# Two cross-attention layers on eight cores: layer 1's 32 heads of 100 rows as 25 tiles of 128 rows

## The chip, the cores and the metric

The kernel runs on the eight cores of one Trainium2 chip, one item of the batch on each, and the cores exchange nothing. The time of a run is the device time of the slowest core, in microseconds. All lengths and starts below are microseconds on core 2, the slowest of the profiled execution, unless they are marked ns. TensorE is PE in the profile (PEld: its weight loads), VectorE DVE, ScalarE ACT, GpSimd POOL, SyncE SP.

## What is computed

Layer 0 has 16 heads of 32 over 100 queries and 361 context tokens, with a layer norm on the context; its output is added to x through a gate. Layer 1 has 32 query heads of 16 in 8 key groups of four (grouped-query attention), and ends in a residual and a layer norm:

```python
# layer 1, for one item: hidden (100, 512), encoder (361, 512)
q = (hidden @ Wq + bq).reshape(100, 8, 4, 16)      # 8 key groups of 4 heads
k = (encoder @ Wk + bk).reshape(361, 8, 16)        # one key head per group
v = (encoder @ Wv + bv).reshape(361, 8, 16)
scores = einsum('lkgd,skd->kgls', q, k) / sqrt(16) + mask   # mask (100, 361)
attn = softmax(scores, axis=-1)
out = einsum('kgls,skd->lkgd', attn, v).reshape(100, 512) @ Wo + bo
x = out + hidden
return (x - mean(x)) * rsqrt(var(x) + 1e-6) * gamma + beta
```

Everything is fp32 to the outside. The scores need near-fp32 accuracy, which the kernel gets from fp32r values split in a high and a low part.

## The kernel before

Each engine has its own program, written out by hand, and they meet at semaphores; an engine that waits holds back all that is behind it in its program. Layer 0 runs until about 56, and the keys and values of layer 1 are made in its course.

**Layer 1's queries.** `queries1(g)` (L525) makes the queries of the g-th head of all eight key groups, 128 rows (key group and dimension) by 100 columns, for g from 0 to 3. VectorE adds the bias (`query1`, L838). For key group 0 ScalarE makes a masked high part (`first_hi`, L711) and VectorE a masked low part (`first_lo`, L842), both per g, and the scores of group 0 are three passes over these and the split keys (L330). All other groups use a stack: 48 rows of queries (high, high, low) against 48 rows of keys (high, low, high), so that one matmul does the three products (L551). The stacks of key groups 1 and 2 (`NEAR1`) are built without a DMA, by two matmuls with picking matrices (`near1`, L554) and one copy (`copy_near`, L233, on VectorE for the first and ScalarE for the second). The others go through DRAM by DMA (L313, L316).

**The loop.** `for s in range(SLOTS1)` stands in every engine's program. Slot s issues the score of head s on TensorE into one of four PSUM banks (`SCORES`), after the exponential of head s-4. VectorE then adds the mask and takes the row's extreme (`mask_and_max`, L733), ScalarE takes the exponential with the row sum (`exp`, L641). In the same slot TensorE transposes the probabilities of head s-3 in three matmuls against the identity (`turn`, L385), and ScalarE or VectorE copies them out (`copy_turned`, L248 and L631; ScalarE two of five, chosen by `evacuator`). In its program ScalarE has the slot's copy ahead of its exponential, VectorE the slot's maximum ahead of its copy. Groups of four matmuls of values by probabilities (L579) with 200 columns each, two heads of the same key group, are put into every second slot from slot 12. The four write to different groups of 32 output partitions.

**The rest.** The row sums are inverted on VectorE (L743), widened on GpSimd (`expand1`, L261), transposed on TensorE (L391, `scale1`) and copied by ScalarE. `page1` (L859) multiplies them into the output on VectorE, once for key groups 0 to 3 within the loop and once at the end. The output projection (`output1`, L597) is four fp32 matmuls of 512 columns: two in slots 25 and 26, two at the end. Four matmuls put the residual into the output bank (`residual1`, L589) in slot 7. GpSimd negates the mask between steps of layer 0 (L910) and makes x1boT, the residual with its bias (L951).

Of the kernel before, what the change touches and what calls it, by code (L numbers as in the profile page):

```python
# [17 lines left out]
ALU = mybir.AluOpType  # L18
# [16 lines left out]
NEAR1 = (1, 2)  # L35
# [7 lines left out]
for _name, _n in (("ident", P), ("heads0", HC), ("heads1", KV1), ("gamma0", NC), ("beta0", NC), ("gate", 1), ("bq1", G1),  # L43
                  ("bk1", 1), ("bo1", NC), ("bv1", P)):
    COLS[_name] = slice(COLS_N, COLS_N + _n)
    COLS_N += _n
# [4 lines left out]
UNITS = H0 + H1  # L51
# [4 lines left out]
def evacuator(u):  # L56

    return "act" if (u % 2 if u < H0 else (u - H0) % 5 in (0, 2)) else "dve"
# [9 lines left out]
PAGE1 = H1 // 2  # L68
SLOTS1 = H1 + LAG_T
SLOT_SCALE1 = (PAGE1 + 5, SLOTS1 - 1)  # L70


def slots1():
    jobs = []
    for s in range(SLOTS1):
        if 0 <= s - LAG_T < H1:
            jobs.append((s, ("head", H0 + s - LAG_T)))
# [6 lines left out]
PIECES1 = ((0, 8), (8, 8), (16, 8), (24, 4), (28, 4))  # L84
# [20 lines left out]
def layers_kernel(nc, ctx_d, cols_d, xT_d, wq0_d, wk0_d, mask0_d, wv0_d, ctxT_d, wk1_d, wv1_d, rows_d, wo0_d, wq1_d,  # L105
                  mask1_d, wo1_d, out_d):
    ctx = ExitStack()
    with ctx:
# [7 lines left out]
        SCORES, TURN = banks[0:4], banks[4:6]  # L116
# [5 lines left out]
        NEAR1_BANKS = {NEAR1[0]: OUT, NEAR1[1]: FILL_B}  # L122
# [12 lines left out]
        mask0, mask1_raw, mask1 = sb("mask0", [P, TK]), sb("mask1_raw", [P, TK]), sb("mask1", [P, TK])  # L135
# [9 lines left out]
        nmax, den, rinv = sb("nmax", [P, UNITS]), sb("den", [P, UNITS]), sb("rinv", [P, UNITS])  # L145
        rden = sb("rden", [P, 2, P])
        scaleT = sb("scaleT", [P, 2, TQ])
        probsT0 = sb("probsT0", [P, NT0, KT, TQ])
# [15 lines left out]
        probsT1 = sb("probsT1", [P, 4, KT, G1, TQ], F32, layer1_stack)  # L164
        x1boT = sb("x1boT", [P, NC, TQ], F32, layer1_stack)
        outT1 = sb("outT1", [P, 2, 2, TQ], F32, layer1_stack)
# [42 lines left out]
        q_parked, q1_stacked = sem("q_parked"), sem("q1_stacked")  # L209
# [16 lines left out]
        def probsT1_of(h):  # L226
            return probsT1[0:KP, h // G1 % 4, :, h % G1, :]
# [5 lines left out]
        def copy_near(eng, copy, kv):  # L233

            eng.wait_ge(near1_done, kv - NEAR1[0] + 1)
# [3 lines left out]
        def copy_turned(eng, copy, n, u, name):  # L239

            eng.wait_ge(turned, n + 1)
            if u < H0:
                out = probsT0_of(u)
            else:
                if u - H0 >= 4 * G1:
                    eng.wait_ge(pv1_done, (u - H0) // (2 * G1) - 1)
                out = probsT1_of(u - H0)
            copy(out, turn_bank(n)[0:KP, 0:KT * TQ].rearrange("p (t q) -> p t q", t=KT)).then_inc(out_of_turn[name], 1)  # L248
# [8 lines left out]
        def expand1(eng, first, n):  # L257

            e, j = first % PAGE1 // 8, first % 8 // 2
            for i in range(2):  # L260
                ins = eng.tensor_copy(  # L261
# [783 lines left out]
```

## Time and profile before

| | |
|---|---|
| three runs | 102.47, 103.98 (median), 112.11 us |
| profiled execution | 103.32 us; its span on the slowest core 101.5 (the cores: 98.5 to 101.5) |
| mean granted clock of core 2 | 0.972 |
| busy: TensorE matmuls / ScalarE / VectorE / GpSimd | 88.5 / 49.2 / 57.1 / 18.2 us |
| layer 1, first score (L330) to last output matmul | 59.42 to 95.98 us |
| one reciprocal, one widening on VectorE, one `page1` near the end | 0.18, 0.27, 0.37 us |
| longest idle time of TensorE's matmuls in layer 1 | 0.77 us, ahead of the first output matmul |
| TensorE's wait for wq of layer 0, ending at 17.19 | 0.73 us |
| DMA engines busy, 28 to 30.5 / 30.5 to 35.5 us | 70% / under 10% |

How to read it: a core's program is one stream for each engine, so a slot of the loop costs what its slowest engine takes, if enough work is queued between the engines, and a whole round through them if it is not. TensorE's busy time contains waits inside its pipeline; the chain of waits gives what an instruction adds.

### The profile page before, as it was taken

The numbers are of one execution on the slowest core, as the hardware profiler recorded it, in microseconds if no ns is written. First come the engines' busy times: TensorE is split into PE (matmuls) and PEld (weight loads), VectorE is DVE, ScalarE is ACT, GpSimd is POOL, SyncE is SP. The second block draws the span as 40 slices with busy tenths as digits, with TensorE's granted clock in tenths as the row PEclk, the third lists the DMA queues.
The fourth block names the chain that finished last, engine by engine and source line by source line (L and its number), as shares of the span: only waits on it lengthen the run. The fifth ranks groups of instructions, "written<-read, shape, count | busy, mean of one in ns | idle before, by whom it ended". The sixth has DMA issues, their size and how long they took to land.

```text
span 101.5 us, 2025 instructions; the slowest of 8 cores (98.5 to 101.5 us)
## 1 busy us (share of the span) xinstructions
PE 88.5 (87%) x686; PEld 69.5 (68%) x686; DVE 57.1 (56%) x190; ACT 49.2 (48%) x146; POOL 18.2 (18%) x36
## 2 busy tenths in 40 slices
PE   3996977998999999999999997999999869998700
PEld 3994856967578986868889894887677546666200
DVE  0000998702693833838421469889998774973170
ACT  5000118001896634959520037899989792862000
POOL 7500372000086921022000300001001010000020
PEclk9999999589999999999999999999999999999995
DMA  1899899999970040799392000480000000000002
GB/s 21 265 198 303 216 191 391 239 193 368 408 284 18 0 146 0 131 169 400 148 172 46 0 0 0 161 151 7 0 0 0 0 6 3 3 0 6 0 0 81
DMA packets 4308, 12.00 MB, mean 118 GB/s; under 512 B 610, under 2 KB 2102, under 8 KB 3866
## 3 DMA queue, kind: packets, MB, share of 16 engines
q1 hardware_dynamic: 4298, 11.87, 41.7%
q8 instruction: 6, 0.10, 0.4%
q14 instruction: 4, 0.03, 0.1%
HBM read 10.34 MB, written 0.99 MB: 112 GB/s over the span
## 4 chain that ended last, share of the span: by engine, by line
PE 64%; issue 12%; DMA 11%; SPq 5%; DVE 4%; POOLq 1%; POOL 0%; ACT 0%; DVEq 0%
PE bank L330 14%; PE bank L385 13%; DMA wq<-in_wq 11%; PE bank L337 5%; PE bank L346 5%; PE bank L551 5%; SPq L272 5%; PE bank L529 4%; PE bank L468 3%; PE bank L579 3%; PE bank L437 3%; PE bank L451 2%; PE bank L597 2%; DVE probsT L248 1%; PE bank L561 1%
## 5 line engine op out<-in xcount | busy, mean ns | idle before, releaser
L641 ACT ACTIVATE probs<-bank,nmax 100x361 f32<-100x361 f32 x48 | 26.6, 562 | 5.8 <-DVE nmax L733 5.3
L733 DVE CUSTOM_DVE_ANT_0 bank<-bank,mask 100x361 f32<-100x361 f32 x48 | 24.9, 550 | 5.4 <-PE bank L551 3.6
L385 PEld LDWEIGHTS bank<-cols,probs 100*121 100x121 f32 x144 | 20.1, 184 | 4.8 <-issue 2.7
L385 PE MATMUL bank<-cols,probs 100*121 100x100 f32 x144 | 22.0, 270 | 0.8 <-DVE probsT L248 0.6
L248 DVE COPY probsT<-bank 121x300 f32<-121x300 f32 x27 | 12.5, 466 | 6.7 <-PE bank L385 6.7
L551 PE MATMUL bank<-k_stack,q_stack 96*100 96x362 f32 x28 | 11.7, 418 | 0.0
L631 ACT ACTIVATE probsT<-bank 121x300 f32<-121x300 f32 x21 | 8.8, 419 | 2.8 <-PE bank L385 2.6
L641 ACT ACTIVATION_READ_ACCUMULATOR probs<-bank,nmax 100x1 f32 x48 | 9.5, 199 | 0.0
L763 DVE BATCH_NORM_STATS2 stats<-ctx_tok 121x6 f32<-121x512 f32 x3 | 2.1, 686 | 10.2 <-DMA ctx_tok<-in_ctx 10.2
L398 PE MATMUL bank<-v 128*128 128x128 f32 x28 | 6.1, 414 | 1.5 <-POOL v L912 1.5
L231 POOL TENSOR_TENSOR wv_lo<-wv,wv_hi 128x1024 fp32r<-128x1024 f32 x2 | 4.7, 2368 | 13.2 <-ACT wv_hi L631 13.2
L579 PE MATMUL bank<-probsT,v 121*32 121x200 f32 (+1 forms) x102 | 7.0, 333 | 0.0
L398 PEld LDWEIGHTS bank<-v 128*128 128x128 f32 x28 | 5.9, 324 | 1.5 <-POOL v L912 1.5
L261 POOL COPY rden<-rinv 100x64 f32<-100x64 f32 (+1 forms) x8 | 1.6, 231 | 29.5 <-DVE rinv L743 29.5
L733 DVE DVE_READ_ACCUMULATOR2_ANT nmax<- 100x1 f32 x48 | 6.8, 141 | 0.0
L551 PEld LDWEIGHTS bank<-k_stack,q_stack 96*100 96x100 f32 x28 | 4.6, 166 | 3.1 <-issue 2.8
L337 PE MATMUL bank<-xT,wq 128*128 128x100 f32 x32 | 5.4, 341 | 0.7 <-DMA wq<-in_wq 0.7
L337 PEld LDWEIGHTS bank<-xT,wq 128*128 128x128 f32 x32 | 5.2, 252 | 1.2 <-issue 0.9
L346 PE MATMUL bank<-aT,wk 128*128 128x362 f32 x16 | 5.5, 488 | 0.0
L906 POOL TENSOR_TENSOR rstd<-moments,nhalf 121x1 f32<-121x1 f32 (+1 forms) x4 | 2.5, 636 | 16.5 <-DVE moments L758 16.5
L597 PE MATMUL bank<-wo,outT 128*100 128x512 f32 x8 | 4.1, 609 | 1.3 <-DVE outT L859 1.3
L739 DVE COPY kT<-bank 128x362 f32<-128x362 f32 x4 | 2.1, 534 | 5.5 <-PE bank L346 3.7
(96 smaller groups left out, 135.0 us busy)
## 6 DMA issues: line engine op xcount, KB each, us to landing
wo<-in_wo SPq DMA_DIRECT2D x2, 1024.0 KB, 14.2
wq<-in_wq SPq DMA_DIRECT2D x2, 512.0 KB, 11.1
wv<-in_wv SPq DMA_DIRECT2D x2, 512.0 KB, 16.5
wq<-in_wq SPq DMA_DIRECT2D x1, 1024.0 KB, 20.1
ctx_tok<-in_ctx SPq DMA_DIRECT2D x3, 256.0 KB, 8.1
wk<-in_wk SPq DMA_DIRECT2D x1, 768.0 KB, 13.3
ctxT<-in_ctxT SPq DMA_DIRECT2D x1, 728.0 KB, 7.1
k_stack<-k_park SPq DMA_DIRECT2D x3, 181.0 KB, 5.2
```

The source lines that it names most:

```text
L248: copy(out, turn_bank(n)[0:KP, 0:KT * TQ].rearrange("p (t q) -> p t q", t=KT)).then_inc(out_of_turn[name], 1)
L330: ins = nc.tensor.matmul(out, l, r, start=(i == 0), stop=(i == n - 1))
L337: ins = nc.tensor.matmul(Q0_BANK[:, o * TQ:(o + 1) * TQ], wq0[:, c, o * P:(o + 1) * P], xT[:, c, :], start=(c == 0 and o == 0), stop=(c == ...
L346: ins = nc.tensor.matmul(K0_BANKS[c][:, 0:KN], wk0[:, c, i, :], aT[:, i, 0:KN], start=(i == 0), stop=(i == NC - 1))
L385: ins = nc.tensor.transpose(turn_bank(n)[0:KP, t * TQ:(t + 1) * TQ], probs[0:TQ, i % NPROBS, t * KP:(t + 1) * KP], ident[0:TQ, 0:TQ])
L398: nc.tensor.matmul(FILL_A[:, 0:P], zeros[:, 0:P], zeros[:, 0:P], start=True, stop=True)
L551: ins = nc.tensor.matmul(bank, q1_stack[:, kv, g, :], k1_stack[:, kv, :], start=True, stop=True)
L579: ins = nc.tensor.matmul(OUT[32 * j:32 * (j + 1), column:column + n * TQ], v1[0:KP, t, kv, :], probsT1[0:KP, kv % 4, t, g:g + n, :], start ...
L597: ins = nc.tensor.matmul(FILL_B[0:TQ, :], outT1[:, page, i, :], wo1[:, 2 * page + i, :], start=False, stop=(page == 1 and i == 1), skip_gr ...
L631: return nc.scalar.activation(out, in_, ACT.Identity, **affine)
L641: nc.scalar.activation(probs[0:TQ, u % NPROBS, 0:TK], bank[0:TQ, 0:TK], ACT.Exp, bias=nmax[0:TQ, u:u + 1], scale=-1.0, accum_out=den[0:TQ, ...
L733: nc.vector.tensor_tensor_reduce(out=bank[0:TQ, 0:TK], in0=bank[0:TQ, 0:TK], in1=mask[0:TQ, :], scale=scale, scalar=F32_MAX, op0=ALU.add, ...
```

## The change

Layer 1's 4 x 100 query columns of a key group are cut in three tiles of 128, and the 16 columns left over in each of the eight groups form one tile more (`TAIL`): 25 tiles for 32 heads. Its masked queries are made on GpSimd, from products of the fourth heads' last 16 rows with a mask by key group. A slot handles one tile: score, maximum, exponential and transposes have 128 rows, the copy 384 columns for 300. Key groups 2, 4 and 6 get their stacks without a DMA, the odd groups by DMA. The order of the tiles puts key groups 0, 2, 4, 6 first, in slots 0 to 12, and the odd ones in slots 13 to 24. The score banks are three, as the fourth holds the second part of the output. Values by probabilities are done in sets of one column tile of four key groups (twelve matmuls of 128 columns), the tail's in 24 matmuls of 16. The first output product waits for the last exponential, and the first two output matmuls stand in slots 25 and 26, after the last score. The sharing of the copies is one to one. The mask comes as 128 rows for each of four kinds of tile, in place of 100 rows.

```diff
-NEAR1 = (1, 2)
+NEAR1 = (2, 4, 6)
...
-    return "act" if (u % 2 if u < H0 else (u - H0) % 5 in (0, 2)) else "dve"
+    return "act" if (u % 2 if u < H0 else (u - H0) % 2 == 0) else "dve"
...
+TAIL = "tail"
+ROWS1 = G1 * TQ
+OVER = ROWS1 - 3 * P
+TILES1 = ((0, 0), (0, 1), (0, 2), TAIL, (2, 0), (2, 1), (4, 0), (4, 1), (6, 0), (6, 1), (2, 2), (4, 2), (6, 2),
+          *((kv, i) for i in range(3) for kv in (1, 3, 5, 7)))
+SLOT_OF = {tile: s for s, tile in enumerate(TILES1)}
+N1 = len(TILES1)
+UNITS = H0 + N1
+SLOTS1 = N1 + LAG_T
+SLOT_SCALE1 = (SLOTS1 - 4, SLOTS1 - 1)
...
+SETS1 = ((TAIL,), *(tuple((kv, i) for kv in (0, 2, 4, 6)) for i in range(3)),
+         *(tuple((kv, i) for kv in (1, 3, 5, 7)) for i in range(3)))
+SLOT_SET1 = {9: 0, 13: 1, 15: 2, 17: 3, 21: 4, 24: 5}
+SET_A, SET_B = 6, 7
...
-PIECES1 = ((0, 8), (8, 8), (16, 8), (24, 4), (28, 4))
+PIECES1 = ((3, slice(0, 1), 3), (2, slice(0, KV1, 2), 12), (0, slice(0, KV1), 16), (1, slice(0, KV1), 20),
+           (2, slice(1, KV1, 2), 24))
+SLOT_PIECE1 = {5: 0, 14: 1, 18: 2, 22: 3, N1: 4}
...
-        SCORES, TURN = banks[0:4], banks[4:6]
+        SCORES, SCORES1, TURN = banks[0:4], banks[0:3], banks[4:6]
...
+        NEAR1_BANKS = {NEAR1[0]: OUT, NEAR1[1]: FILL_B, NEAR1[2]: FILL_A}
+        OUT1 = [OUT, FILL_A]
...
+                if u - H0 >= NPROBST1:
+                    eng.wait_ge(pv1_done, set_of(TILES1[u - H0 - NPROBST1]) + 1)
+                out, width = probsT1_of(u - H0), P
+            copy(out, turn_bank(n)[0:KP, 0:KT * width].rearrange("p (t q) -> p t q", t=KT)).then_inc(out_of_turn[name], 1)
...
-            far = slice(NEAR1[-1] + 1, KV1)
+            far = slice(1, KV1, 2)
...
+                elif i == 0:
+                    for half in range(2):
+                        ins = nc.tensor.transpose(turn_bank(n)[:, half * P:(half + 1) * P], rden1[:, half, :], ident)
                 else:
-                    for half in range(2):
-                        ins = nc.tensor.transpose(turn_bank(n)[:, half * TQ:(half + 1) * TQ], rden[0:TQ, half, :], ident[0:TQ, 0:TQ])
+                    nc.tensor.matmul(turn_bank(n)[:, P:P + OVER], rden1[:, 3, :], cols[:, COLS["place1"]], start=True, stop=True)
+                    ins = nc.tensor.transpose(turn_bank(n)[:, 0:P], rden1[:, 2, :], ident)
...
+                pe.wait_ge(exped, max(H0, H0 + s + 1 - len(SCORES1)))
+                if TILES1[s] == TAIL:
+                    pe.wait_ge(q1_tail_ready, 2)
+                    ins = three_pass(bank, lambda i: [q[:, :, :].rearrange("p k r -> p (k r)") for q in (q1_tail_hi, q1_tail_lo)],
                                      lambda i: (k1_hi[:, :], k1_lo[:, :]), 1)
...
+                    kv, i = TILES1[s]
+                    place = slice(i * P, (i + 1) * P)
+                    if kv < SPREAD1:
+                        pe.wait_ge(q1_first_ready, i + 2)
+                        ins = three_pass(bank, lambda _: [q[:, kv, :, :].rearrange("p g q -> p (g q)")[:, place]
+                                                          for q in (q1_wide_hi, q1_wide_lo)],
+                                         lambda _: (k1_hi[:, :], k1_lo[:, :]), 1)
...
+                        if (kv, i) == (NEAR1[0], 0):
+                            pe.wait_ge(k1_stacked, 3 * 16)
+                            pe.wait_ge(q1_zero, 2 * 16)
+                        if kv in NEAR1:
+                            pe.wait_ge(near1_ready[kv], 1)
+                        if (kv, i) == (1, 0):
+                            pe.wait_ge(q1_stacked, 3 * 16)
+                        ins = nc.tensor.matmul(bank, q1_stack[:, kv, :, :].rearrange("r g q -> r (g q)")[:, place], k1_stack[:, kv, :],
+                                               start=True, stop=True)
                 ins.then_inc(scored, 1)
...
+            def values_by_probs1(n, kvs=range(KV1)):
+
+
+                tiles = [tile for tile in SETS1[n] if tile == TAIL or tile[0] in kvs]
+                for tile in tiles:
+                    wait_copied(pe, TURN_OF["head", H0 + SLOT_OF[tile]])
+                for t in range(KT):
+                    for tile in tiles:
+                        probs_t = probsT1_of(SLOT_OF[tile])[:, t, :]
+                        if tile == TAIL:
+                            for kv in range(KV1):
+                                j = kv // 2
+                                ins = nc.tensor.matmul(OUT1[1][32 * j:32 * (j + 1), P:P + OVER], v1[0:KP, t, kv, :],
+                                                       probs_t[:, kv * OVER:(kv + 1) * OVER], start=(kv % 2 == 0 and t == 0),
+                                                       stop=(kv % 2 == 1 and t == KT - 1), skip_group_check=True)
+                        else:
+                            kv, i = tile
+                            j, e = kv // 2, kv % 2
+                            ins = nc.tensor.matmul(OUT1[i // 2][32 * j:32 * (j + 1), i % 2 * P:(i % 2 + 1) * P], v1[0:KP, t, kv, :],
+                                                   probs_t, start=(n == 1 and t == 0), stop=(e == 1 and t == KT - 1),
+                                                   skip_group_check=True)
+                if SETS1[n][-1] == tiles[-1]:
...
+                if g % 2 == 0:
+                    pe.wait_ge(page1_ready, g // 2 + 1)
+                ins = nc.tensor.matmul(FILL_B[0:TQ, :], outT1[:, g * TQ:(g + 1) * TQ], wo1[:, g, :],
+                                       start=False, stop=(g == G1 - 1), skip_group_check=True)
...
+                if s in NEAR1:
+                    near1(s)
                 for n, job in turns_of(1, s):
+                    if job == ("scale1", 1):
+                        values_by_probs1(6, (1, 3, 5))
                     turn(n, job)
-                m, step = divmod(s - 12, 2 * G1)
-                t = step // 2
-                if 0 <= m < 3 and step % 2 == 0 and t < KT:
-                    values_by_probs1([(2 * m + i, g, 2) for g in (0, 2) for i in (0, 1)], (t,), t == KT - 1)
-                if s == 7:
+                if s in SLOT_SET1:
+                    values_by_probs1(SLOT_SET1[s])
+                if s == 10:
                     residual1()
-                if s in (SLOT_SCALE1[0] + 4, SLOT_SCALE1[0] + 5):
-                    output1(0, s - SLOT_SCALE1[0] - 4)
-                if H1 <= s < H1 + KT:
-                    values_by_probs1([(KV1 - 2, 0, 2), (KV1 - 2, 2, 2)], (s - H1,))
-            values_by_probs1([(KV1 - 1, 0, 2), (KV1 - 1, 2, 1)], range(KT))
-            values_by_probs1([(KV1 - 1, 3, 1)], range(KT), True)
-            output1(1, 0)
-            output1(1, 1)
+                if s in (SLOTS1 - 3, SLOTS1 - 2):
+                    output1(s - (SLOTS1 - 3))
+            values_by_probs1(6, (7,))
+            output1(2)
+            output1(3)
...
+                        part = slice(0, 2 * P) if i == 0 else slice(2 * P, ROWS1)
+                        copy(scaleT1[:, part], turn_bank(n)[:, 0:part.stop - part.start]).then_inc(out_of_turn["act"], 1)
...
+            first_lo(G1 - 2)
...
+                dve.wait_ge(pv1_done, (SET_A, SET_B)[page])
+                nc.vector.tensor_tensor(outT1[:, part], OUT1[page][:, 0:part.stop - part.start], scaleT1[:, part], ALU.mult) \
+                    .then_inc(page1_ready, 1)
+
+            def invert1(piece):
+                i, kvs, last = PIECES1[piece]
+                dve.wait_ge(exped, H0 + last + 1)
+                nc.vector.reciprocal(rinv1[:, i, kvs], den1[:, i, kvs]).then_inc(inverted1, 1)
...
                 if s == 0:
                     query1(G1 - 1)
-                    first_lo(G1 - 2)
-                if s == 1:
                     first_lo(G1 - 1)
-                if s == NEAR1[0] + 1:
-                    copy_near(dve, nc.vector.tensor_copy, NEAR1[0])
                 if s == 1:
                     dve.wait_ge(q1_hi_ready, 1)
                     minus(nc.vector, q1_lo[:, :, :], q1[:, :, :], q1_hi[:, :, :]).then_inc(q1_lo_ready, 1)
+                if s in (NEAR1[0], NEAR1[2]):
+                    copy_near(dve, nc.vector.tensor_copy, s)
...
+                if s in SLOT_PIECE1:
+                    invert1(SLOT_PIECE1[s])
+                if s == N1:
                     dve.wait_ge(inverted1, len(PIECES1))
-                    expand1(nc.vector, *PIECES1[-1]).then_inc(expanded1_last, 1)
-                if s == SLOT_SCALE1[0] + 4:
+                    expand1(nc.vector, len(PIECES1) - 1).then_inc(expanded1_last, 1)
                     page1(0)
             page1(1)
...
-                if g == 0:
-                    pool.wait_ge(loaded["mask1"], 16)
-                    times(mask1[0:TQ, :], mask1_raw[0:TQ, :], -1.0).then_inc(mask1_ready, 1)
...
+            pool.wait_ge(loaded["mask1"], 16)
+            times(mask1[:, :, :], mask1[:, :, :], -1.0).then_inc(mask1_ready, 1)
...
+            over = slice(TQ - OVER, TQ)
+            for part, tail, ready in ((q1_hi, q1_tail_hi, q1_hi_ready), (q1_lo, q1_tail_lo, q1_lo_ready)):
+                pool.wait_ge(ready, 1)
+                nc.gpsimd.tensor_tensor(
+                    tail[:, :, :], cols[:, COLS["heads1"]].rearrange("p (k o) -> p k o", o=1).to_broadcast([P, KV1, OVER]),
+                    part[:, G1 - 1, over].bitcast(F32).rearrange("p (o r) -> p o r", o=1).to_broadcast([P, KV1, OVER]), ALU.mult) \
+                    .then_inc(q1_tail_ready, 1)
...
+            "mask1": np.ascontiguousarray(a["mask_Bx1xSxS2_ff0"][b, 0][mask_rows].reshape(4, P, TK).transpose(1, 0, 2)),
```

The same edits in `exp`, `mask_and_max`, `turn` and `copy_turned` give 128 rows to layer 1 and 100 to layer 0, `expand1` and the reciprocals go by column tile, and the rows of the output weights follow the queries' order.

## Rows read from the trace of the kernel before

**Rows 1.** Windows of layer 1: stretch, its length, busy time (instructions) of each engine, clock.
```profile
70.30:75.22 4.92, 4.92 (x50) 3.51 (x48) 4.58 (x19) 4.74 (x16) 0.06 (x1) 1.00 0.00 0
...
80.80:88.72 7.92, 7.15 (x60) 4.71 (x58) 5.78 (x22) 5.18 (x17) 0.48 (x3) 1.00 0.02 4
```

**Rows 2.** Timeline, layer 1's start: start, duration, engine, line, operation; releaser in brackets.
```profile
59.42 0.16 PEld L330 LDWEIGHTS bank<-k_hi,q_wide_hi 128*100 128x100 f32 x1
...
59.89 0.31 DVE L845 SCALAR_TENSOR_TENSOR q_wide_lo<-q,cols,q_wide_hi 128x100 fp32r<-128x100 f32 x1
...
64.44 0.17 PEld L551 LDWEIGHTS bank<-k_stack,q_stack 96*100 96x100 f32 x1
```

**Rows 3.** Timeline, from the last score to the last output matmul.
```profile
88.72 0.16 PEld L551 LDWEIGHTS bank<-k_stack,q_stack 96*100 96x100 f32 x1 [0.32 <-issue]
...
89.16 0.54 DVE L733 CUSTOM_DVE_ANT_0 bank<-bank,mask 100x361 f32<-100x361 f32 x1
...
89.62 0.84 DVE L248 COPY probsT<-bank 121x300 f32<-121x300 f32 x2
...
89.80 0.56 ACT L641 ACTIVATE probs<-bank,nmax 100x361 f32<-100x361 f32 x1
...
94.02 1.96 PE L597 MATMUL bank<-wo,outT 128*100 128x512 f32 x4 [0.56 <-DVE outT L859]
```

**Rows 4.** Chain that ended last, in order of time: start, share of time, what.
```profile
49.77 1.17 PE bank L451 x48
...
64.03 0.36 PE bank L561 x2
...
67.28 0.88 PE bank L589 x8
...
72.77 0.48 PE bank L579 x8
73.25 0.34 PE bank L551
73.58 0.30 PE bank L385 x3
73.88 0.17 PE bank L551
...
84.94 0.86 PE bank L597 x2
```

**Rows 5.** Timeline, ScalarE between two exponentials, and a score that waits for one.
```profile
66.20 0.41 ACT L631 ACTIVATE probsT<-bank 121x300 f32<-121x300 f32 x1
...
66.50 0.56 ACT L641 ACTIVATE probs<-bank,nmax 100x361 f32<-100x361 f32 x1
...
67.04 0.56 ACT L641 ACTIVATE probs<-bank,nmax 100x361 f32<-100x361 f32 x1
...
83.00 0.56 ACT L641 ACTIVATE probs<-bank,nmax 100x361 f32<-100x361 f32 x1
...
83.88 0.17 PEld L551 LDWEIGHTS bank<-k_stack,q_stack 96*100 96x100 f32 x1 [0.26 <-ACT probs L641]
```

**Rows 6.** Groups by form, 57 to 101.5 us: busy us, mean ns, idle before.
```profile
L248 DVE COPY probsT<-bank 121x300 f32<-121x300 f32 x19 | 8.8, 466 | 1.4 <-PE bank L385 1.4
...
L631 ACT ACTIVATE probsT<-bank 121x300 f32<-121x300 f32 x13 | 5.4, 416 | 1.8 <-PE bank L385 1.7
...
L236 DVE CAST q_stack<-bank 48x400 fp32r<-48x400 f32 x1 | 0.6, 567 | 0.2 <-PE bank L561 0.2
...
L631 ACT ACTIVATE q_stack<-bank 48x400 fp32r<-48x400 f32 x1 | 0.5, 499 | 0.3 <-PE bank L561 0.3
```

**Rows 7.** Groups by form of GpSimd, whole run.
```profile
L951 POOL TENSOR_TENSOR x1boT<-x1T,cols 128x400 f32<-128x400 f32 x1 | 0.9, 855 | 10.8 <-DVE x1T L834 10.8
...
L910 POOL TENSOR_SCALAR mask<-mask_raw 100x361 f32<-100x361 f32 x1 | 0.5, 500 | 0.0
```

**Rows 8.** TensorE's granted clock in 40 slices of 2.54 us, tenths of full speed.
```profile
PEclk9999999589999999999999999999999999999995
```

More of the change, by code:

```diff
@@ L65, with set_of @@
 Q_ROWS = 3 * DH1
-PAGE1 = H1 // 2
-SLOTS1 = H1 + LAG_T
-SLOT_SCALE1 = (PAGE1 + 5, SLOTS1 - 1)
+TAIL = "tail"
[8 more added lines that the diff above has]
+SLOT_SCALE1 = (SLOTS1 - 4, SLOTS1 - 1)
+NPROBST1 = 16
+SETS1 = ((TAIL,), *(tuple((kv, i) for kv in (0, 2, 4, 6)) for i in range(3)),
+         *(tuple((kv, i) for kv in (1, 3, 5, 7)) for i in range(3)))
+SLOT_SET1 = {9: 0, 13: 1, 15: 2, 17: 3, 21: 4, 24: 5}
+SET_A, SET_B = 6, 7
+def set_of(tile):
+    return next(n for n, tiles in enumerate(SETS1) if tile in tiles)
 def slots1():
@@ L373, in turn @@
                 elif i == 0:
-                    pe.wait_ge(expanded1, sum(first < PAGE1 for first, _ in PIECES1))
+                    pe.wait_ge(expanded1, len(PIECES1) - 1)
                 else:
-                    pe.wait_ge(expanded1, len(PIECES1) - 1)
                     pe.wait_ge(expanded1_last, 1)
@@ L560, in near1 @@
                 for part, q in enumerate((q1_hi, q1_lo)):
-                    ins = nc.tensor.matmul(NEAR1_BANKS[kv][0:3 * DH1, 0:G1 * TQ], picks[:, kv - NEAR1[0], part, :],
+                    ins = nc.tensor.matmul(NEAR1_BANKS[kv][0:3 * DH1, 0:G1 * TQ], picks[:, NEAR1.index(kv), part, :],
                                            q[:, :, :].rearrange("p g q -> p (g q)"), start=(part == 0), stop=(part == 1))
                 ins.then_inc(near1_done, 1)
-            def values_by_probs1(parts, tiles, done=False):
-                for kv, g, n in parts:
-                    for h in range(kv * G1 + g, kv * G1 + g + n):
-                        wait_copied(pe, TURN_OF["head", H0 + h])
-                if parts[0][0] == 4:
-                    pe.wait_ge(page1_ready, 1)
-                for t in tiles:
-                    for kv, g, n in parts:
-                        page, e, j = kv // 4, kv // 2 % 2, 2 * (kv % 2) + g // 2
-                        column = (2 * page + g % 2) * TQ
-                        ins = nc.tensor.matmul(OUT[32 * j:32 * (j + 1), column:column + n * TQ], v1[0:KP, t, kv, :],
-                                               probsT1[0:KP, kv % 4, t, g:g + n, :],
-                                               start=(e == 0 and t == 0), stop=(e == 1 and t == KT - 1), skip_group_check=True)
-                if done:
@@ L729, in _, with mask_and_max @@
         def _(dve):
-            def mask_and_max(u, bank, mask, scale):
+            def mask_and_max(u, rows_n, bank, mask, scale):
                 dve.wait_ge(scored, u + 1)
-                nc.vector.tensor_tensor_reduce(out=bank[0:TQ, 0:TK], in0=bank[0:TQ, 0:TK], in1=mask[0:TQ, :], scale=scale,
+                nc.vector.tensor_tensor_reduce(out=bank[0:rows_n, 0:TK], in0=bank[0:rows_n, 0:TK], in1=mask, scale=scale,
                                                scalar=F32_MAX, op0=ALU.add, op1=ALU.min,
-                                               accum_out=nmax[0:TQ, u:u + 1]).then_inc(maxed, 1)
+                                               accum_out=nmax[0:rows_n, u:u + 1]).then_inc(maxed, 1)
             def keys0(c):
```

144 lines of the change are left out of this document (59 added, 85 removed).

## The prediction

> **What bounds the kernel now.** I read the windows of layer 1's loop first, then the chain of waits, then single instructions in order of time. The loop's first score on the stacked queries (slot 4) starts at 64.44 us and its last at 88.72 [rows 1 to 3]: 28 heads, 27 steps, 24.3 us, 0.90 us a slot. In the six slots from 70.30 to 75.22 TensorE is busy for the whole 4.92 us, while VectorE has 4.58 and ScalarE 4.74 [rows 1]. So TensorE sets the pace there, and the other two stand 5% behind it: a gain on TensorE alone would soon end at them. From 80.80 to 88.72 the same engine is busy 7.15 of 7.92, and VectorE and ScalarE only 5.78 and 5.18: here the first half of the output projection stands in the loop.
>
> The chain gives TensorE's slot. A stacked score takes 0.17 us and three transposes 0.30, and after every second head a group of four matmuls of the values takes 0.48 and makes the next score 0.34 instead of 0.17 [rows 4]. That is 0.47 a slot and 0.65 a group.
>
> **The other engines' slot.** On ScalarE one exponential follows another after 0.54 us and a copy after 0.30 [rows 5]. On VectorE the maximum holds the engine for 0.46 and a copy for 0.38 (two in 0.84, the second 0.46 long) [rows 3]. Their rows are free-dimension work: a copy of 48 partitions by 400 takes 499 ns on ScalarE and 567 on VectorE, one of 121 by 300 takes 416 and 466 [rows 6], so partitions don't enter, and 100 to 128 rows costs the exponential and the maximum nothing. The copy of transposed probabilities grows from 300 to 384 elements. By those slopes (0.83 and 1.01 ns an element) that is 0.07 and 0.085 us. Copies are shared half and half after the change: ScalarE needs 0.54 + 0.37/2 = 0.725 us a slot, VectorE 0.46 + 0.47/2 = 0.695.
>
> **TensorE after, slots 4 to 23 (20 slots).** The score stays at 0.17. A transpose streams 128 columns of the identity for 100: between nothing and 0.30 x 1.28 = 0.38 for three. I take 0.38, as the stream is the part that grows, and a slot is 0.55: 11.0 us. A set of values is three groups of four matmuls with 128 columns. Layer 0 does six groups of 100 columns in 1.17 us [rows 4], 0.195 each, so 0.25 at 128; with the 0.17 that the next score loses, 0.92 a set (bounds: 3 x 0.195 = 0.6 without the loss, and three groups at 0.65 x 128/200, 1.25). Four sets lie in these slots: 3.7. The set of the tail tile has 24 matmuls of 16 columns, 48 records. Nothing of 16 columns is in the trace: 1.17 us is what 48 records take at 100 columns, and 16% of that, 0.19, is the other end; I take 0.6. Two more pairs that build stacks without a DMA cost 0.36 each, the residual 0.88 [rows 4]. Sum 11.0 + 3.7 + 0.6 + 0.7 + 0.9 = 16.9 us. The Trainium skill (TensorE: Matmul & The Clock Gate, section "Wait — 56ns, not 53.3ns?") says that matmuls never start closer than about 25 ns, however narrow. By that the tail set would take 48 x 25 = 1.2 us, an estimate, and the forecast rise by at most 0.6; the layer-0 row has 24 ns a record at 100 columns, which neither proves nor breaks it.
>
> **Why the loop takes longer than TensorE's sum.** The change leaves three score banks. One bank's round is 0.44 from score to maximum, 0.64 to the exponential [rows 3], 0.88 to the next score that waited for it [rows 5]: 1.96 us. Over three banks that is 0.65 a slot, against 0.49 over four. It is below ScalarE's 0.725, so plain slots run at ScalarE's pace and TensorE idles 0.17 in each: 20 x 0.725 = 14.5. But little can be queued ahead. Two slots with a set need 2 x 0.55 + 0.92 = 2.0 on TensorE against 1.45 on ScalarE, so each of the four sets adds 0.55: 2.2. The residual at slot 10 adds 0.5 in the same way, the tail set 0.3. Slots 4 to 8 also build the stacks of key groups 4 and 6 just ahead of their use: the score of slot 6 waits for TensorE's pair, the exponential of slot 4 and a 0.50 copy on ScalarE behind it, that of slot 8 for a 0.57 copy on VectorE. I get 0.8 and 0.4 for these. Loop: 14.5 + 2.2 + 0.5 + 0.3 + 1.2 = 18.7 us, between 16.9 (all buffered) and 22.3 (each round of three banks also waits behind a copy of 0.47 on VectorE and one of 0.37 on ScalarE: 2.8/3 = 0.92 a slot, plus 2.2 for the sets, 1.2 for the stacks and 0.5 for the residual). Before: 24.3. **Gain 5.6**, 2.0 to 7.4. Check of the method on the stretch 70.30 to 75.22: 6 x 0.47 + 3 x 0.65 = 4.8 against 4.92.
>
> **Start.** The first tile's 128 columns span two quarter groups, so its score needs the second masked low part, ready at 59.89 + 0.31 = 60.20, where the score before began at 59.42 [rows 2]: +0.9. After it the maximum of slot 1 stands behind the low part of the fourth group on VectorE, the pair for key group 2 behind the low part of all queries, and slot 3 is the tail tile, which needs two products on GpSimd. x1boT has 400 elements in 855 ns [rows 7], so one of 128 takes about 0.3. They run beside the pair on TensorE. Slot 4 starts at about 65.6 for 64.44: **+1.2** (0.9 to 1.6).
>
> **End.** Counted from the last score (T). Before, T is 88.72 and the output projection ends at 94.02 + 1.96 = 95.98 [rows 3]: 7.3 us. After, ScalarE copies the first scale ahead of the last exponential, which starts at T + 1.8 for T + 1.1, and ends at 2.5. Only then do reciprocal, expansion and the first product run on VectorE (0.4 and 0.4), and TensorE, with set 5 and one head's transposes done at 2.1, idles until 3.4. Then 0.86 for one output matmul [rows 4], a head's transposes 0.4, 0.86 again, the last head 0.4 and its copy 0.5: 6.5. The last key group's values use a single column group, 3 x 2 x 0.107 = 0.64 plus 0.3 to drain, behind the scale's transposes: 7.9. Product 0.5, two outputs 1.96: T + 10.3. So **+3.0**; bounds +1.9 (no idle of TensorE at 2.1) and +3.3. The two output matmuls that before delayed the loop are thus not saved, only moved to where VectorE's last steps hold them.
>
> **Elsewhere.** The mask is 128 x 4 x 361 and its negation moves behind the picks on GpSimd, at about 46 us. One of 361 took 500 ns [rows 7]; four times that is 2.0, ending before 49, and its cover lasts to the first maximum at 60; gone, it would cost all that it is late. Its load is 0.6 MB more, last in the queue, and the DMA engines stand idle from about 30 to 35 us before; it is needed at 46. The stacks of the odd key groups come by DMA for slot 13 instead of slot 12, about 73 us; covered. SyncE issues as many DMAs as before. Zero for all, and layer 0's stages are untouched.
>
> **Sum** against the profiled execution, 103.3 us (span 101.5 and 1.8 around it; 0.7 below the median of 103.98): 103.3 + 1.2 - 5.6 + 3.0 = **101.9 us**, 1.4% less.
>
> **Rivals.**
> (a) *All buffered*: queues even the sets out, TensorE is never idle in the loop (16.9), start +0.9, end +2.4 as the last exponential isn't held. For it: between 70.30 and 75.22 it was never idle. Against: three banks for four. 103.3 - 7.4 + 0.9 + 2.4 = 99.2.
> (b) *Three banks decide*: it ends slower. Place: each score waits for the exponential three slots back. Price 0.92 a slot. It decides once a round is over 3 x 0.725 = 2.2 us, and it is 1.96 before any queueing, so two copies in the way suffice. 103.3 + 1.2 - 2.0 + 3.0 = 105.5.
> (c) *The clock falls* in the end's 1.3 us of idling, longer than any idle of TensorE in layer 1 before. The clock row has 5 and 8 tenths in the eighth and ninth slice, about 18 to 23 us, after a wait of 0.73 us for a weight, and full clock through all of layer 1 [rows 8]; at 1.2 GHz four output matmuls of 0.86 and the last groups cost twice: +4, 105.9. The Trainium skill (same page, "What's actually happening") has idling as what throttles to half rate, which speaks against moving work into this gap; the trace has gaps of 0.8 in layer 1 without a fall.
> (d) *Nothing lost*: 25 tiles for 32 at the old 0.90 and the old ends, 103.3 - 6.3 = 97.0. Against: two output matmuls move out of those 0.90.
>
> **Chances.** Forecast 0.50, its own range 100.4 to 103.2; (a) 0.30; (b) 0.10; (c) 0.05; (d) 0.05. Something like 2% can be told from no change: below 101.25 is faster, above 105.4 slower. A fifth of the forecast's share lies under 101.25: faster 0.30 + 0.05 + 0.08 = 0.43. Of (b) and (c) 0.12 ends above 105.4. Within 0.45. The range reaches into (a) and most of the way to (b): 98.8 to 104.9.
>
> **What would show it.** Right: slot 4 about 6.2 us after the first old start (65.6 on this core's scale); scores about 0.73 apart in slots without a set, 1.3 after one; scores waiting for exponentials in the list of waits, where now they hardly do; ScalarE over 90% busy in plain slots; an idle of about 1.3 us on TensorE before the first output matmul, waiting for VectorE's product; 10.3 us from last score to last output. Wrong: TensorE busy throughout slots 13 to 24 (a); 0.9 a slot without sets (b); a granted clock under 1 ahead of the last output (c); transposes at 0.30 or far over 0.38; the maximum or exponential longer on 128 rows than the 0.46 and 0.54 here. Late masks or stacks would show as one long wait at the first maximum or at slot 13.

## The result and the profile after

Over 22 runs of each on the same chips, the medians are 111.09 us before and 109.36 us after. In 12 of the 22 runs after, two or more cores ran at a granted clock near 0.83 and the run took over 109 us, and 13 of the 22 before took over 110 us; every comparison below uses the other runs and, in a profile, the cores outside that state. By these the changed kernel is 1.2% faster: the ratio is 0.9881, with a 95% interval from 0.9836 to 0.9926, and their times lie from 101.3 to 102.7 us, before from 102.5 to 104.0. That is clear of noise, but below the 2% from which the prediction wanted to speak of faster. The profiled execution took 103.09 us, with a span of 101.3 on core 6.

Layer 1 has the same length on every such core, to 0.03 us, so its stages tell more than the times of the slowest core. **Start** is from the first query matmul (L529; L559 after) to the first stacked score (slot 4), **loop** from there to the last score, **end** to the end of the last output matmul:

| us | start | loop | end | sum |
|---|---|---|---|---|
| before | 7.72 | 24.28 | 7.27 | 39.3 |
| after | 8.85 | 18.69 | 10.64 | 38.2 |
| difference | +1.1 | -5.6 | +3.4 | -1.1 |
| forecast | +1.2 | -5.6 | +3.0 | -1.4 |

Behind the last output matmul the slowest core takes 5.5 us in both kernels.

The windows of the three stages, core 6 of the kernel after, the first one 0.02 us short (stretch, length, busy time and instructions of TensorE, its weight loads, VectorE, ScalarE and GpSimd, granted clock, DMA share, GB/s):

```profile
57.60:66.43 8.83, 7.05 (x49) 6.01 (x50) 5.30 (x18) 3.78 (x11) 1.67 (x3) 1.00 0.06 21
66.43:85.12 18.69, 17.63 (x239) 14.86 (x238) 15.23 (x54) 15.54 (x49) 0.91 (x3) 1.00 0.12 30
85.12:95.76 10.64, 9.30 (x77) 5.28 (x75) 3.56 (x14) 3.83 (x11) 0.30 (x1) 1.00 0.01 2
```

TensorE is busy for 94% of the loop, ScalarE for 83%, VectorE for 81%: TensorE is the busiest, as it was before [rows 1], but it doesn't bound every slot, as is seen below. In the end the other two are busy for a third of the time, and each engine waits in turn.

The groups by form that answer to [rows 6], and those of the transposes and the tail tile's values (busy us, mean ns, idle before):

```profile
L686 ACT ACTIVATE probs<-bank,nmax 128x361 f32<-128x361 f32 x25 | 14.0, 563 | 4.9 <-DVE nmax L776 4.9
L776 DVE CUSTOM_DVE_ANT_0 bank<-bank,mask 128x361 f32<-128x361 f32 x25 | 13.1, 539 | 3.9 <-PE bank L588 3.4 <-PE bank L357 0.6
L275 DVE COPY probsT<-bank 121x384 f32<-121x384 f32 x12 | 6.6, 552 | 1.7 <-PE bank L412 1.6
L670 ACT ACTIVATE probsT<-bank 121x384 f32<-121x384 f32 x13 | 6.3, 487 | 3.9 <-PE bank L412 3.9
L615 PE MATMUL bank<-probsT,v 121*32 121x16 f32 x48 | 0.7, 186 | 0.0
```

The exponential takes 563 ns on 128 rows, the maximum 539; on 100 rows they took 561 and 543. So a row more costs nothing, and seven of each are saved. The copies of 384 elements take 552 and 487 ns where the slopes gave 551 and 486.

The chain of waits through slots 13 to 18 of the kernel after (start, share, what), to be read beside [rows 4]:

```profile
75.32 0.56 PE bank L412 x3
75.88 0.79 PE bank L621 x24
76.67 0.36 PE bank L588
77.03 0.33 PE bank L412 x3
77.36 0.17 PE bank L588
77.53 0.33 PE bank L412 x3
77.86 0.79 PE bank L621 x24
78.65 0.37 PE bank L588
```

A score still takes 0.17 us, three transposes 0.33 (forecast 0.38), a set 0.79 and the next score 0.20 more (0.99 for a forecast of 0.92). Two slots with one set take 1.98, all of it TensorE's.

The timeline where the loop does not go at that pace, slots 5 and 6:

```profile
67.29 0.19 PEld L588 LDWEIGHTS bank<-k_stack,q_stack 96*128 96x128 f32 x1
...
68.19 0.49 ACT L670 ACTIVATE q_stack<-bank 48x400 fp32r<-48x400 f32 x1
...
68.80 0.19 PEld L588 LDWEIGHTS bank<-k_stack,q_stack 96*128 96x128 f32 x1 [0.94 <-ACT probs L686]
...
68.83 0.40 PE L588 MATMUL bank<-k_stack,q_stack 96*128 96x362 f32 x1 [0.77 <-ACT q_stack L670]
```

Slot 6 is the first use of key group 4, and its score comes 1.51 us after slot 5's. Its matmul idles 0.77 us for the stack's copy, which ends at 68.68. Slot 8's score, the first use of key group 6, comes 0.75 us after slot 7's, right behind VectorE's copy of that stack: 0.25 more than TensorE's own 0.50.

The timeline of the end, which answers to [rows 3]:

```profile
85.12 0.19 PEld L588 LDWEIGHTS bank<-k_stack,q_stack 96*128 96x128 f32 x1
...
87.14 0.56 ACT L686 ACTIVATE probs<-bank,nmax 128x361 f32<-128x361 f32 x1
...
87.54 0.59 PE L412 MATMUL bank<-cols,probs 128*121 128x128 f32 x3
...
87.82 0.18 DVE L910 RECIPROCAL rinv<-den 128x4 f32<-128x4 f32 x1 [0.70 <-ACT probs L686]
88.03 0.20 DVE L292 COPY rden<-rinv 128x64 f32<-128x64 f32 x1
88.14 0.42 DVE L904 TENSOR_TENSOR outT<-bank,scaleT 128x256 f32<-128x256 f32 x1
...
88.70 1.07 PE L639 MATMUL bank<-wo,outT 128*100 128x512 f32 x2 [0.57 <-DVE outT L904]
...
93.80 1.96 PE L639 MATMUL bank<-wo,outT 128*100 128x512 f32 x4 [0.47 <-DVE outT L904]
```

The last exponential starts 2.0 us after the last score (0.44 + 0.64 without a queue, [rows 3]), the reciprocal waits 0.70 for it, the widening and the first product stand behind, and TensorE idles 0.57.

### The profile page after: what moved, and what is told of

It is laid out like the page before. It is cut to its first block, busy times and chain, and to the rows that moved or that the text cites. A ratio compares the mean times of both kernels' runs of the same rounds, so it can differ in the third digit from the quotient of the medians.

```text
span 101.3 us, 2065 instructions; the slowest of 8 cores (97.8 to 101.3 us)
## 1 busy us (share of the span) xinstructions
PE 86.7 (86%) x751; PEld 68.9 (68%) x751; DVE 52.5 (52%) x169; ACT 46.0 (45%) x132; POOL 20.0 (20%) x36
## 4 chain that ended last, share of the span: by engine, by line
PE 60%; issue 15%; DMA 10%; SPq 4%; DVE 4%; ACT 3%; POOLq 1%; POOL 0%; DVEq 0%; ACTq 0%
PE bank L357 15%; PE bank L412 11%; DMA wq<-in_wq 10%; PE bank L373 6%; PE bank L364 5%; SPq L299 4%; PE bank L588 4%; PE bank L498 3%; PE bank L467 3%; PE bank L621 3%; PE bank L559 3%; PE bank L481 3%; ACT probs L686 2%; DVE bank L776 1%; PE bank L599 1%
## 5 line engine op out<-in xcount | busy, mean ns | idle before, releaser
L686 ACT ACTIVATE probs<-bank,nmax 128x361 f32<-128x361 f32 (+1 forms) x41 | 22.8, 563 | 6.6 <-DVE nmax L776 6.3
L776 DVE CUSTOM_DVE_ANT_0 bank<-bank,mask 128x361 f32<-128x361 f32 (+1 forms) x41 | 21.2, 549 | 5.4 <-PE bank L588 3.4
L412 PEld LDWEIGHTS bank<-cols,probs 128*121 128x121 f32 (+1 forms) x123 | 17.5, 184 | 3.8 <-issue 2.6
L412 PE MATMUL bank<-cols,probs 128*121 128x128 f32 (+1 forms) x123 | 19.2, 274 | 0.5 <-DVE probsT L275 0.4
L275 DVE COPY probsT<-bank 121x384 f32<-121x384 f32 (+1 forms) x20 | 10.4, 518 | 6.9 <-PE bank L412 6.8
L670 ACT ACTIVATE probsT<-bank 121x384 f32<-121x384 f32 (+1 forms) x21 | 9.7, 463 | 4.9 <-PE bank L412 4.9
L588 PE MATMUL bank<-k_stack,q_stack 96*128 96x362 f32 x21 | 8.7, 415 | 0.8 <-ACT q_stack L670 0.8
L686 ACT ACTIVATION_READ_ACCUMULATOR probs<-bank,nmax 128x1 f32 (+1 forms) x41 | 8.2, 201 | 0.0
L621 PE MATMUL bank<-probsT,v 121*32 121x128 f32 x144 | 6.0, 277 | 0.0
L776 DVE DVE_READ_ACCUMULATOR2_ANT nmax<- 128x1 f32 (+1 forms) x41 | 5.7, 140 | 0.0
```

What stands on the lines that cost most here:

```text
L275: copy(out, turn_bank(n)[0:KP, 0:KT * width].rearrange("p (t q) -> p t q", t=KT)).then_inc(out_of_turn[name], 1)
L412: ins = nc.tensor.transpose(turn_bank(n)[0:KP, t * width:(t + 1) * width], probs[0:width, i % NPROBS, t * KP:(t + 1) * KP], ident[0:width, ...
L588: ins = nc.tensor.matmul(bank, q1_stack[:, kv, :, :].rearrange("r g q -> r (g q)")[:, place], k1_stack[:, kv, :], start=True, stop=True)
L621: ins = nc.tensor.matmul(OUT1[i // 2][32 * j:32 * (j + 1), i % 2 * P:(i % 2 + 1) * P], v1[0:KP, t, kv, :], probs_t, start=(n == 1 and t == ...
L670: return nc.scalar.activation(out, in_, ACT.Identity, **affine)
L686: nc.scalar.activation(probs[0:rows_n, u % NPROBS, 0:TK], bank[0:rows_n, 0:TK], ACT.Exp, bias=nmax[0:rows_n, u:u + 1], scale=-1.0, accum_o ...
```

## The experiments

Lengths are of the stages named above. "After" is the changed kernel.

**1. Stacks one slot earlier.**

```diff
+NEAR_SLOT1 = {2: 2, 3: 4, 5: 6}
...
-                if s in NEAR1:
-                    near1(s)
+                if s in NEAR_SLOT1:
+                    near1(NEAR_SLOT1[s])
...
-                if s == NEAR1[1]:
-                    copy_near(act, copy, s)
+                if s == 3:
+                    copy_near(act, copy, NEAR1[1])
...
-                if s in (NEAR1[0], NEAR1[2]):
-                    copy_near(dve, nc.vector.tensor_copy, s)
+                if s in (2, 5):
+                    copy_near(dve, nc.vector.tensor_copy, NEAR_SLOT1[s])
```

> The kernel after, with the queries' stack of key group 4 made in slot 3 instead of 4 (TensorE's pair and ScalarE's copy) and that of key group 6 in slot 5 instead of 6. If the price of 0.8 us for slot 6's wait and 0.4 for slot 8's is right, the loop from slot 4's score to the last score falls from 18.7 us by 0.6 to 1.0, and no score in slots 6 to 8 waits for a stack's copy; slot 4 may begin up to 0.2 later. Rival: the stacks are beside the path, three banks set the pace there, and the loop stays within 0.2 of 18.7.

Measured: loop 17.95 for 18.69, start 9.22 for 8.85, end unchanged. The loop's 0.74 is as expected, but half of it is no gain: key group 4's pair of matmuls now stands ahead of slot 4, so 0.37 us of TensorE's work went from the loop into the start (forecast up to 0.2). The other 0.37 is saved. The wait for the stack is shorter, and not gone as was expected. The timeline of core 3, slot 6:

```profile
64.22 0.49 ACT L671 ACTIVATE q_stack<-bank 48x400 fp32r<-48x400 f32 x1
...
64.86 0.41 PE L589 MATMUL bank<-k_stack,q_stack 96*128 96x362 f32 x1 [0.25 <-ACT q_stack L671]
```

So the wait for the stack was on the path. It is 0.25 us for 0.77, and the steps behind it, up to slot 10, give 0.15 of that back to waits for the other engines.

**2. Four score banks.**

```diff
-        SCORES, SCORES1, TURN = banks[0:4], banks[0:3], banks[4:6]
+        SCORES, SCORES1, TURN = banks[0:4], banks[0:4], banks[4:6]
```

with all 400 output columns in `OUT`, and the stack of key group 6 built there.

> The kernel after, with four score banks instead of three: the whole output (400 columns) in one bank, which is free from slot 4 on. Theory A (the account of the prediction): three banks don't bound a plain slot, but keep TensorE from working ahead of a set, so each set costs the others 0.5 us; a fourth bank gives part of it back: loop 18.7 to between 17.2 and 18.2. Rival B: the score of a slot and the transposes of the head three slots back wait for the same exponential, so a fourth bank moves nothing: 18.5 to 18.7. Start and end the same in both.

Measured: 8.85, 18.69, 10.64, the same as after in each stage. The window of its loop on core 2:

```profile
62.11:80.79 18.68, 17.63 (x239) 14.86 (x238) 15.23 (x54) 15.54 (x49) 0.90 (x3) 1.00 0.11 30
```

Rival B's figure came out. The fourth bank is worth nothing here: in slot s TensorE also transposes tile s-3, so it waits for that exponential whatever the banks. The prediction's reason for the price of a set ("The change leaves three score banks. ... But little can be queued ahead") falls, whatever the price.

**3. The kernel before with three score banks.** Its `scores1`, `mask_and_max` and `exp` take `banks[0:3]`.

> The kernel before, with three score banks in layer 1 instead of four; nothing else. One round through a bank is 1.96 us, 0.65 a slot, under the 0.79 that a slot with its share of values costs TensorE. So the price is small by the theory: loop (first stacked score to last score) 24.3 to between 24.3 and 25.0. Rival: three banks are what eats the change's gain, so the old loop loses too, by 1.5 us or more.

Measured: loop 24.29 on three of the four cores compared and 24.65 on the fourth, for 24.28; where the 0.36 on that one core comes from is not known (experiment 8's run of the kernel before also has a spread, 0.2, between cores). On the other three, three banks cost the old loop nothing. Rival (b) of the prediction is out from both sides.

**4. A lag of four slots, with four banks.**

```diff
-LAG_T = 3
+LAG_T = 4
...
-SLOT_SET1 = {9: 0, 13: 1, 15: 2, 17: 3, 21: 4, 24: 5}
+SLOT_SET1 = {9: 0, 13: 1, 15: 2, 17: 3, 21: 4, 25: 5}
```

> The kernel after with four score banks, and the transposes of a tile four slots behind its score instead of three (so set 5 and the first product are one slot later). Four banks alone left the loop at 18.69 us. Theory now: TensorE's lead over the other engines is held by the lag, since in every slot it stops for the exponential of three slots back, whatever the banks; so with a lag of four the loop falls by 0.7 to 2.0, and TensorE's waits for exponentials in plain slots go. The end grows by one head's transposes and copy, 0.3 to 0.8. Rival: VectorE and ScalarE set the pace in plain slots by their own work (0.70 and 0.73 a slot), no lead helps, and the loop stays within 0.3 of 18.7.

Measured: loop 19.75, end 10.88, start 8.78: the loop is 1.06 longer instead of shorter, which neither the theory nor the rival had.

**5. The same with six buffers of probabilities** (`NPROBS = 6`).

> As the kernel with four score banks and a lag of four slots, with six buffers of probabilities instead of four. There the loop took 19.75 us, 1.06 longer, and ScalarE's exponential of slot s waited for the transposes of s-4, which with a lag of four stand in slot s itself. With six buffers that wait is gone. Theory: TensorE's lead is held by the lag, so now the loop falls below 18.69, to 16.8 to 18.2. Rival: TensorE's own work with its sets and the waits for the two stacks make the 18.69, and it stays within 0.3 of it.

Measured: loop 19.76 again, so the buffers were not it. The steps from one stacked score to the next, beside those of the kernel after, tell where the time goes: 0.37 more before slot 6, where the wait for the stack is longer, 0.25 more at slot 9, and 0.35, 0.24 and 0.32 more at the sets in slots 13, 17 and 21; 0.28 and 0.20 less in the plain slots 8 and 20. Core 2, who waited for whom in 60 to 95 us (us in total, times, longest), and the set in slot 17:

```profile
PEld bank L620 <- ACT probsT L669: 0.6, 2, 0.3
...
76.37 0.62 PEld L620 LDWEIGHTS bank<-probsT,v 121*32 121x32 f32 x24 [0.33 <-ACT probsT L669]
```

The edits moved the transposes by a slot, and set 5, but not the sets in slots 13, 17 and 21. With a lag of four, each of these holds a tile that was transposed in the slot just before, and waits for its copy. So the runs show what a longer lag costs with the sets where they are. Whether the lag limits TensorE's lead once the sets move too was not run, and the two plain slots that became shorter speak for it; it stays open.

**6. The sets cut in three**, a part of four matmuls in each of slots 13 to 24.

```diff
-SLOT_SET1 = {9: 0, 13: 1, 15: 2, 17: 3, 21: 4, 24: 5}
+SLOT_SET1 = {9: 0, 24: 5}
+SLOT_THIRD1 = {s: (n, s - first) for first, n in ((13, 1), (16, 2), (19, 3), (22, 4)) for s in range(first, first + 3)}
...
+                if s in SLOT_THIRD1:
+                    values_by_probs1(SLOT_THIRD1[s][0], ts=(SLOT_THIRD1[s][1],))
```

> The kernel after with each of the four sets in the loop cut in its three parts of four matmuls, one part in each of slots 13 to 24, in place of a whole set in slots 13, 15, 17 and 21 (set 5 stays in slot 24). If a set's price is the burst (0.55 us each beyond what the other engines would take), even parts of 0.25 + 0.2 fit beside ScalarE's 0.73 in part, and the loop gets 0.5 to 1.2 shorter. Rival: TensorE's work is the price; each part loses 0.2 us at the next score, eight more such losses, and the loop gets 0.5 to 1.6 longer.

Measured: loop 20.22, 1.53 longer; the end is 0.72 shorter, for which no cause was looked for, so the sum is 0.8 longer. Its chain of waits on core 0:

```profile
71.43 0.36 PE bank L622 x8
71.79 0.36 PE bank L589
72.15 0.33 PE bank L413 x3
72.48 0.35 PE bank L622 x8
```

The rival's sign and size came out: 1.05 a slot, all TensorE, where a slot and a third of a set took 0.50 + 0.33 = 0.83. Its sum, eight losses of 0.20 at the next score, is not the whole of it. A part also takes 0.36 by itself where a third of a set takes 0.26, so with eleven parts ahead of the last score TensorE's work in the loop grows by 11 x 1.05 less 11 x 0.50 + 4 x 0.99, 2.1 us, and about 0.6 of its waits goes. To keep its matmuls of one kind together is worth more here than an even load.

**7. The old sharing of copies**, ScalarE two of five: `% 5 in (0, 2)` for `% 2 == 0` in `evacuator`.

> The kernel after with the sharing of the copies of before: ScalarE two of five, VectorE three. If plain slots go at the pace of the busier of the two, ScalarE falls from 0.74 to 0.71 a slot (0.54 + 0.4 x 0.42) and VectorE rises from 0.70 to 0.75 (0.46 + 0.6 x 0.48), so the loop changes by under 0.3 either way in sum, a little longer. Rival: ScalarE alone sets the pace, and the loop gets 0.4 or more shorter.

Measured: loop 19.20, 0.51 longer, start and end unchanged. The sign is the theory's, the size is beyond its 0.3. The sharing one to one is part of the change's gain: without it the whole change would be worth 0.6 us and not 1.1.

**8. Without the first two output matmuls, after and before.** The call of `output1` in slots 25 and 26 is taken out of either kernel.

> The kernel after without the first two of the four output matmuls (half of the projection is left out). If the forecast's end is right, they cost two times 0.86 and what they make later ones wait, so that the end, 10.64 us, gets 1.6 to 2.4 shorter; loop and start unchanged. Rival: TensorE stands idle there anyway, waiting for the last exponential, and less than 1.0 is gained.

> The kernel before without the first two of its four output matmuls, which stand in slots 25 and 26 of the loop (half of the projection is left out). By the account they hold TensorE 1.7 us and, with the wait for their product, make the loop of 24.28 us 2.0 to 3.3 shorter, the end unchanged: about as much as they cost the new kernel in its end, so the change moved them and saved nothing. Rival: in the loop they were hidden behind VectorE and ScalarE, the loop gets less than 1.0 shorter, and moving them to the end was a loss of its own.

Measured: after, the end is 8.71 for 10.64, 1.93 shorter, and the loop the same. Before, the loop is 22.30 to 22.50 for 24.28, 1.8 to 2.0 shorter (forecast at least 2.0), and the end the same. The two matmuls cost 1.9 us in either place. So of the 5.6 us that the loop lost, 1.9 went into the end. The other 3.7 is the rest of the change together, with the tiles, the sets, the stacks and the sharing of copies (0.5 by experiment 7); no run takes the tiles alone.

**9. The first product ahead of the last reciprocal.**

```diff
+                if s == N1:
+                    page1(0)
                 if s in SLOT_PIECE1:
                     invert1(SLOT_PIECE1[s])
```

with the call behind `expand1` taken out.

> The kernel after, with the first output product ahead of the last reciprocal and widening on VectorE, so that it no longer waits for the last exponential. If the idle of TensorE before the first output matmul is the wait for that exponential and the two steps behind it, the end (last score to end of the last output matmul, 10.6 us) gets 0.4 to 0.6 shorter, until the product waits for set 5 instead. Rival: the product waits for set 5 already, and the end stays within 0.15 of 10.6.

Measured on cores 4 to 7: end 10.26 for 10.64, 0.38 shorter, just under the 0.4 to 0.6 expected. The timeline of core 6:

```profile
83.95 0.56 ACT L686 ACTIVATE probs<-bank,nmax 128x361 f32<-128x361 f32 x1
...
84.56 0.42 DVE L904 TENSOR_TENSOR outT<-bank,scaleT 128x256 f32<-128x256 f32 x1 [0.64 <-PE bank L621]
84.90 0.17 DVE L910 RECIPROCAL rinv<-den 128x4 f32<-128x4 f32 x1
85.10 0.25 PEld L639 LDWEIGHTS bank<-wo,outT 128*100 128x100 f32 x2 [0.35 <-issue]
85.13 1.07 PE L639 MATMUL bank<-wo,outT 128*100 128x512 f32 x2 [0.19 <-DVE outT L904]
```

The product now waits for set 5, as expected, and TensorE's idle time before the first output matmul is 0.19 for 0.57. The 0.38 between them is what the end gained.

**10. Without the residual's four matmuls in slot 10.**

> The kernel after without the four matmuls of the residual in slot 10 (the residual is left out). If TensorE's work sets the loop throughout, as the cut sets suggest (1.5 us longer), the loop of 18.69 gets 0.75 to 0.95 shorter, all of the 0.87 they take. If plain slots go at ScalarE's pace as the prediction had it, they cost only the 0.5 by which they exceed the slack, and 0.3 to 0.6 is gained.

Measured: loop 18.16, 0.53 shorter of the 0.87 they take. So it is not TensorE's work all through: in slot 12 the other engines' pace takes up a third of them, in size as the prediction had it (0.5). Its chain on core 4 shows who takes over:

```profile
69.16 0.38 PE bank L588
69.53 0.02 issue
69.56 0.54 DVE bank L774
70.10 0.06 DVE nmax L774
70.16 0.42 DVE probsT L275
70.58 0.14 issue
70.72 0.56 PE bank L412 x3
```

It is VectorE, with its maximum and its copy, and not ScalarE, to which the prediction gave the pace.

**11. A combined kernel**: 1, 2 and 9, and both first output matmuls in slot 26.

> The kernel after with the stacks of key groups 4 and 6 made one slot earlier, four score banks (which alone changed nothing), the first product ahead of the last reciprocal, and both first output matmuls in slot 26, behind the transposes of slots 25 and 26. By the single runs: start 8.85 + 0.37, loop 18.69 - 0.74, end 10.64 - 0.38, and 0.3 more off the end since a head's transposes move into TensorE's idle time: 37.4 us from the first query to the last output for 38.18, and 39.28 before. Rival: the gains of the end overlap, and the sum is 37.7 or more.

> The combined kernel (stacks one slot earlier, four score banks, first product ahead of the last reciprocal, first two output matmuls in slot 26), timed. Its look took 37.1 us from the first query to the last output against 39.28 before and 38.18 after the change: 2.2 and 1.1 us less. Against the kernel before: a ratio of 0.975 to 0.983. Rival: part of it goes in the spread of the cores' start (the slowest core decides), and the ratio is 0.985 or more.

Measured: start 9.22, loop 17.95, end 9.93, sum 37.1 on all cores: 1.1 us less than after, 2.2 less than before. The terms expected are met, and they add up to 37.1, not to the 37.4 written there. Timed, it is at 0.9823 of the kernel before, interval 0.968 to 0.9967, within the 0.975 to 0.983 expected. It is faster than the kernel before; that it is so by 2% is not shown. That it is faster than the changed one is shown by the stage lengths, not by these times, whose interval holds 0.9881 as well. The start of the profiled execution's slowest core was at 57.89 us against 52.85 on its fastest, over four times the 1.1 us, so the spread ahead of layer 1 covers the difference in such a comparison.

## Why the prediction was right in direction and wrong in level

**The time of the run: wrong.** The forecast of 101.9 us was the profiled 103.3 less 1.4, and the range went from 98.8 to 104.9. Over 22 runs the medians are 111.09 before and 109.36 after. The step that failed is the base of the sum: one of the three runs shown had taken 112.11, and I took the profiled execution as the level of all runs and gave the other level nothing in the range, where it turned out to hold more than half of the runs of either kernel. Neither kernel's steps explain that distance, since both have it. Beside it, 1.4% less was forecast, and the ratio says 1.2%, with the forecast inside its interval. In the chances, a fifth of 0.50 is 0.10, not 0.08.

**Start: right.** +1.1 for +1.2. The first masked score waited for the second low part, and the fourth head's low part and the pair of key group 2 put off slot 4.

**Loop: the sum right, partly by luck.** 18.69 for 18.7. By stretches, from the loads of the scores: slots 4 to 9 4.76 us (forecast 5 x 0.725 + 1.2 = 4.8), 9 to 13 3.68 (3.7), 13 to 19 6.19 (6.0), 19 to 24 4.06 (4.2). But three terms were off or wrongly reasoned. TensorE's slot is 0.50, not 0.55, as three transposes of 128 columns take 0.33, and a set is 0.99, not 0.92: two slots with a set are 2.0 only because the two errors cancel, which is luck. "Scores about 0.73 apart in slots without a set" is wrong slot by slot: they are 0.50 apart behind a set and 0.75 to 0.93 where TensorE waits, and only the average holds; ScalarE, for which I wrote over 90% in plain slots, is busy 83% of the loop, and where TensorE waits in experiment 10 it is for VectorE. And the bank that was said to limit the lead doesn't (experiments 2 and 3); what does is open (4 and 5).

What holds is an estimate from the steps and the chain of the kernel after: 20 slots of 0.50, four sets of 0.99, 0.82 for the tail set, 0.72 for two pairs and 0.87 for the residual are 16.4 us of TensorE's own work. The other 2.3 are its waits: 1.0 ahead of slot 6's score and 0.25 ahead of slot 8's for the stacks, and about 1.1 within slots 8, 13, 20 and 21 for the other engines.

**End: right in kind, 0.3 short.** +3.4 for +3.0. The last exponential started at 2.0 us, not 1.8, the last product at 8.3, not 7.9. The idle time was 0.57, not 1.3, as TensorE's work ahead of it ended at 3.0 us, not 2.1 (87.54 + 0.59 in the timeline), and the output matmul began at 3.6, not 3.4. That the output matmuls were moved and not saved is shown (8).

**Costed at nothing: right.** The mask's negation ran from 46.50 to 47.90, 1.40 us instead of 2.0, and no maximum waited for it.

**The rivals.** (a) all buffered: out, at 18.69 for 16.9, though its sign came nearly true: from slot 13 to the last score TensorE is busy 10.04 of 10.25 us, and waits mainly ahead of slot 9. (b) three banks: out. (c) the clock: it was 1.00 through all of the end (third window above), where TensorE's matmuls idle 0.57 at most; the Trainium skill's statement that idling throttles (TensorE: Matmul & The Clock Gate, "What's actually happening") was not put to the test by gaps this short. (d) nothing lost: out by the 1.9 us of (8) and the 1.1 of the start.

## What to carry to other kernels

Fewer and fuller tiles save what each instruction costs apart from its partitions (seven of 32 slots here), and beside it count what the new tiling makes later: a first tile that needs two inputs and work pushed behind the last tile took back 4.5 of 5.6 us, and a stack made just ahead of its use cost 1.0 in the loop. A matmul moved from a loop bound by TensorE into the end is not saved, and a scarce resource (a bank, a buffer) is worth one run before it is blamed. When a lag is changed, what reads its results has to move with it.

## What the runs showed of the hardware

A matmul of the tail tile's values has 16 columns, and the form row above has 48 records in 0.7 us of busy time (0.63 in the chain), 13 to 15 ns a record. The Trainium skill (TensorE: Matmul & The Clock Gate, "Wait — 56ns, not 53.3ns?") says that start to start never drops below about 25 ns, by which the prediction gave 1.2 us for the tail set, as an estimate. The measurement decides: with the outputs in four groups of 32 partitions, two adjacent matmuls in each, a record takes 13 to 15 ns.

Going from a group of column-split matmuls to a full one costs 0.17 us before [rows 4] and 0.20 after, each time. I had it as a term, but not as the reason against small groups, which experiment 6 shows: 1.05 us for a slot with a third of a set, where the same work in whole sets comes to 0.83.
